# Layer 1's B and C rows: through an HBM scratch and a broadcast DMA, in place of TensorE's spreads

## The diff under test

Layer 1's B and C are copied once to R0 as fp32 (32 rows), stored to two scratch tensors in HBM, and read back pair by pair, each read with a source that repeats the two rows for all 128 partitions: 256 KB for a pair of B rows, 128 KB for a pair of C rows. The targets are four pairs of buffers that layer 0 has finished with. The first four pairs are asked for before the loop's loads of weights, the other four between them, before the weights of steps 13, 15, 18 and 20. VectorE reads the rows from SBUF. The spreads of layer 1, its bf16 split and the tile CS[1] go.

```diff
+LOAD_BC = {13: 4, 15: 5, 18: 6, 20: 7}
...
-        CS = [sb(f"CS{ly}", [3 * BC, L], BF16) for ly in range(2)]
+        CS = sb("CS", [3 * BC, L], BF16)
...
+        scr_b = nc.dram_tensor("rows_b", [DS, L], F32, kind="Internal").ap()
+        scr_c = nc.dram_tensor("rows_c", [DS, OWN], F32, kind="Internal").ap()
+        Brows = [B0s[:, 0], B0s[:, 1], hs[:, 2].rearrange("p h t -> p (h t)"), prod[:, 2].rearrange("p h t -> p (h t)")]
+        Crows = [cz[:, 0], cz[:, 1], yg[:, 0], yg[:, 1]]
+        NBC = len(Brows)
...
+            def store_bc():
+                sp.wait_ge(sm("bc1_rows"), 1)
+                sp.dma_start(scr_b, R0[0:DS]).then_inc(sm("bc1_stored"), 16)
+                sp.dma_start(scr_c, R0[DS:BC, L - OWN:]).then_inc(sm("bc1_stored"), 16)
+                sp.wait_ge(sm("bc1_stored"), 32)
+
+            def load_bc(m):
+                if m < NBC:
+                    sp.wait_ge(sm(("bmul_done", "bmul_done", "cmul0", "ysum0")[m]), (DS - 2, DS - 2, DS - 1, DS - 1)[m])
+                    sp.wait_ge(sm(("cz_moved", "cz_moved", "y0T_ready", "y0T_ready")[m]), (1, 1, NH, NH)[m])
+                else:
+                    sp.wait_ge(sm("bmul1_done"), 2 * (m - NBC + 1))
+                    sp.wait_ge(sm("cmul1"), m - NBC + 1)
+                b = scr_b[2 * m:2 * m + 2].rearrange("n t -> (n t)").unsqueeze(0).broadcast_to([P, 2 * L])
+                c = scr_c[2 * m:2 * m + 2].rearrange("n t -> (n t)").unsqueeze(0).broadcast_to([P, 2 * OWN])
+                sp.dma_start(Brows[m % NBC], b).then_inc(sm(f"ld_bc{m % NBC}"), 16)
+                sp.dma_start(Crows[m % NBC], c).then_inc(sm(f"ld_bc{m % NBC}"), 16)
...
             load_ffn(1)
+            store_bc()
+            for m in range(NBC):
+                load_bc(m)
             for s in range(NGU, STEPS):
+                if s in LOAD_BC:
+                    load_bc(LOAD_BC[s])
                 load_gate_up(s)
...
-                A(CS[1][:], PS[0:3 * BC, xp_bank[1], 0:L], ACT.Copy, scale=0.5).then_inc(sm("bc1_ready1"), 1)
                 act_e.wait_ge(sm("bc_ready0"), 1)
-                A(R0[:], PS[0:3 * BC, xp_bank[1], 0:L], ACT.Copy, scale=0.5).then_inc(sm("bc1_ready1"), 1)
+                A(R0[0:BC], PS[0:BC, xp_bank[1], 0:L], ACT.Copy, scale=0.5).then_inc(sm("bc1_rows"), 1)
...
-            def spread_BC1(k):
-                if k:
-                    pe.wait_ge(sm("bmul1_done"), k)
-                if k and k % 2 == 0:
-                    pe.wait_ge(sm("cmul1"), k // 2)
-                if k % 2:
-                    for i in range(2):
-                        pe.matmul(PS[:, BB, L + i * OWN:L + (i + 1) * OWN], pickrow(DS + k - 1 + i), CS[1][:, L - OWN:], start=True, stop=True)
-                pe.matmul(PS[:, BB, 0:L], pickrow(k), CS[1][:], start=True, stop=True).then_inc(sm("bc1_spread"), 1)
...
                 down(s - LAG)
-                if s + 1 in STATE:
-                    if STATE[s + 1] == 0:
-                        pe.wait_ge(sm("bc_ready1"), 1)
-                        pe.wait_ge(sm("xhi_ready"), 1)
-                    spread_BC1(STATE[s + 1])
...
             make_du(1)
-            split_bc(1)
...
             def bmul1(k):
                 n = DS + k
-                v.wait_ge(sm("bc1_spread"), k + 1)
+                m = k // 2
+                v.wait_ge(sm(f"ld_bc{m % NBC}"), 32 * (m // NBC + 1))
                 v.wait_ge(sm("scan_done"), n - NB + 1)
-                v.tensor_tensor(dBu[:, n % NB], du[1], PS[:, BB, 0:L].unsqueeze(1).broadcast_to([P, NH, L]),
-                                ALU.mult).then_inc(sm("bmul1_done"), 1)
+                row = Brows[m % NBC][:, (k % 2) * L:(k % 2 + 1) * L]
+                v.tensor_tensor(dBu[:, n % NB], du[1], row.unsqueeze(1).broadcast_to([P, NH, L]), ALU.mult).then_inc(sm("bmul1_done"), 1)
...
             def cmul1(m):
                 v.wait_ge(sm("scan_done"), DS + 2 * m + 2)
-                v.wait_ge(sm("bc1_spread"), 2 * m + 2)
+                v.wait_ge(sm(f"ld_bc{m % NBC}"), 32 * (m // NBC + 1))
...
-                    c = PS[:, BB, L + i * OWN:L + (i + 1) * OWN].unsqueeze(1).broadcast_to([P, NH, OWN])
+                    c = Crows[m % NBC][:, i * OWN:(i + 1) * OWN].unsqueeze(1).broadcast_to([P, NH, OWN])
```

More of the change, by code:

```diff
@@ L153, in flamingo_gated_block @@
         du = [sb(f"du{ly}", [P, NH, L])[:] for ly in range(2)]
-        CS = [sb(f"CS{ly}", [3 * BC, L], BF16) for ly in range(2)]
-        warm = CS[0][:]
+        CS = sb("CS", [3 * BC, L], BF16)
+        warm = CS[:]
         R0 = sb("R0", [3 * BC, L])
@@ L668, in spread_B0 @@
                 for i in range(2):
-                    ins = pe.matmul(PS[:, B0, i * L:(i + 1) * L], pickrow(2 * m + i), CS[0][:], start=True, stop=True)
+                    ins = pe.matmul(PS[:, B0, i * L:(i + 1) * L], pickrow(2 * m + i), CS[:], start=True, stop=True)
                 ins.then_inc(sm("bb_ready"), 1)
@@ L676, in spread_C0 @@
                 for i in range(2):
-                    ins = pe.matmul(PS[:, 2 + m % 2, i * L:(i + 1) * L], pickrow(DS + 2 * m + i), CS[0][:], start=True, stop=True)
+                    ins = pe.matmul(PS[:, 2 + m % 2, i * L:(i + 1) * L], pickrow(DS + 2 * m + i), CS[:], start=True, stop=True)
                 ins.then_inc(sm("cc0_ready"), 1)
-            def spread_BC1(k):
-                if k:
-                    pe.wait_ge(sm("bmul1_done"), k)
-                if k and k % 2 == 0:
-                    pe.wait_ge(sm("cmul1"), k // 2)
-                if k % 2:
-                    for i in range(2):
-                        pe.matmul(PS[:, BB, L + i * OWN:L + (i + 1) * OWN], pickrow(DS + k - 1 + i), CS[1][:, L - OWN:], start=True, stop=True)
-                pe.matmul(PS[:, BB, 0:L], pickrow(k), CS[1][:], start=True, stop=True).then_inc(sm("bc1_spread"), 1)
             def ysum(k):
@@ L989, in make_u1, with split_bc @@
                                            op0=ALU.add, op1=ALU.mult).then_inc(sm("u_ready1"), 1)
-            def split_bc(ly):
+            def split_bc():
                 mid, lo = slice(BC, 2 * BC), slice(2 * BC, 3 * BC)
[L994 to L998, removed]
+                v.wait_ge(sm("bc1_ready0"), 1)
+                link(v.tensor_tensor(R0[:], PS[0:3 * BC, xp_bank[0], 0:L], CS[:], ALU.subtract))
+                v.tensor_copy(CS[mid], R0[mid])
+                link(v.tensor_copy(CS[lo], R0[lo]))
+                v.tensor_tensor(CS[lo], R0[lo], CS[lo], ALU.subtract).then_inc(sm("bc_ready0"), 1)
             def take_proj0():
@@ L1003, in take_proj0 @@
                 v.tensor_copy(dtlo[:], PS[3 * BC:XP, xp_bank[0], 0:L]).then_inc(sm("dtlo_ready0"), 1)
-                v.tensor_copy(CS[0][:], PS[0:3 * BC, xp_bank[0], 0:L]).then_inc(sm("bc1_ready0"), 1)
+                v.tensor_copy(CS[:], PS[0:3 * BC, xp_bank[0], 0:L]).then_inc(sm("bc1_ready0"), 1)
             def make_du(ly):
@@ L1070, in _ @@
             take_proj0()
-            split_bc(0)
+            split_bc()
             make_du(0)
```

## The program it belongs to

```python
x_dbl = jnp.einsum('bdl,ed->bel', x, x_proj_w)
dt_low, Bm, Cm = jnp.split(x_dbl, [dt_rank, dt_rank + d_state], axis=1)   # d_state = 16
dt = jax.nn.softplus(jnp.einsum('brl,dr->bdl', dt_low, dt_proj_w) + dt_proj_b[None, :, None])
def step(state, inp):
    d, b, c, u = inp
    dA = jnp.exp(d[..., None] * A)
    state = state * dA + (d * u)[..., None] * b[:, None, :]
    y = jnp.einsum('bdn,bn->bd', state, c)
    return (state, y)
```

## Where the time went without the edit

| what | value |
|---|---|
| median of 3 runs | 192.38 us |
| the profiled execution: time, span of its slowest core | 191.36 us, 189.5 us |
| busy: TensorE, VectorE, ScalarE, GpSimd | 177.5, 147.0, 125.4, 97.5 us |
| read from HBM | 24.18 MB, 128 GB/s over the span |
| VectorE, mean of one: scan L1035, bmul1 L1157, gate L1141 and L1142, weigh L1149 | 1216, 680, 688, 687, 686 ns |
| cmul1 L1168, two ops | 0.75 us |
| ScalarE's copies of B and C, L412 and L414 | 0.38, 0.37 us, at 30.2 and 30.5 us |
| split_bc(1), VectorE | 49.10 to 50.58 us; the first operation on the logits starts at 50.97 |

### One profiled run, no edit

The page is one execution under the profiler, slowest core; times in us unless marked ns, Lnnn a source line. Parts: engine busy times, 40 slices in busy tenths (PEclk is TensorE's granted clock), DMA queues, the critical chain, the costliest instruction groups (busy, mean ns, idle before and its releaser), DMA issues.

```text
span 189.5 us, 3347 instructions; the slowest of 8 cores (189.0 to 189.5 us)
## 1 busy us (share of the span) xinstructions
PE 177.5 (94%) x1176; PEld 154.5 (82%) x1176; DVE 147.0 (78%) x271; ACT 125.4 (66%) x248; POOL 97.5 (51%) x92
## 2 busy tenths in 40 slices
PE   5797999878999999999999999999999999998993
PEld 4674765557899999999999999999999999866672
DVE  0599999997794849989479894888948989266993
ACT  3788899888775766877647876935868522342432
POOL 2129787999217954555845848548587111211100
PEclk9999999999999999999999999999999999999999
DMA  6999991000029975667998666562211100000000
GB/s 160 259 302 322 338 364 45 0 0 0 3 60 233 315 227 166 166 169 167 221 290 213 166 168 169 165 164 59 59 55 55 55 3 2 0 0 3 0 0 28
DMA packets 8671, 24.51 MB, mean 129 GB/s; under 512 B 1352, under 2 KB 1480, under 8 KB 8272
## 3 DMA queue, kind: packets, MB, share of 16 engines
q1 hardware_dynamic: 8368, 23.21, 43.2%
q10 hardware_dynamic: 288, 1.10, 2.1%
HBM read 24.18 MB, written 0.13 MB: 128 GB/s over the span
## 4 chain that ended last, share of the span: by engine, by line
PE 70%; DVE 11%; POOL 8%; issue 5%; ACT 3%; DMA 2%; DVEq 0%; POOLq 0%
PE banks L800 23%; PE banks L812 22%; PE banks L798 12%; POOL dBu L318 5%; PE banks L634 3%; DVE hs L1035 3%; DMA pa<-in_pa 2%; PE banks L781 2%; DVE prod L1047 1%; POOL taps L341 1%; DVE work L980 1%; PE banks L745 1%; PE banks L889 1%; PE banks L689 1%; ACT L417 1%
## 5 line engine op out<-in xcount | busy, mean ns | idle before, releaser
L335 POOL TENSOR_TENSOR wlo<-rawgu,whi 128x512 fp32r<-128x512 f32 x46 | 58.4, 1293 | 35.5 <-ACT whi L439 31.3
L800 PE MATMUL banks<-xsp,whi 128*128 128x256 f32 x368 | 67.0, 283 | 0.0
L800 PEld LDWEIGHTS banks<-xsp,whi 128*128 128x128 f32 x368 | 57.0, 190 | 0.1
L798 PE MATMUL banks<-xsp,wlo 128*128 128x256 f32 x184 | 54.3, 295 | 0.0
L812 PE MATMUL banks<-rawd,work 128*128 128x256 f32 x192 | 44.9, 379 | 0.0
L1035 DVE TENSOR_TENSOR_SCAN hs<-banks,dBu 128x512 f32<-128x512 f32 x32 | 38.8, 1216 | 1.5
L812 PEld LDWEIGHTS banks<-rawd,work 128*128 128x128 f32 x192 | 34.9, 190 | 3.9
L551 ACT ACTIVATE work<-banks 128x512 f32<-128x512 f32 x24 | 14.3, 597 | 35.0 <-PE banks L800 34.3
L798 PEld LDWEIGHTS banks<-xsp,wlo 128*128 128x128 f32 x184 | 35.0, 190 | 1.1
L1141 DVE SCALAR_TENSOR_TENSOR work<-work,banks 128x512 f32<-128x512 f32 x24 | 16.5, 688 | 18.9 <-ACT work L551 18.8
L450 ACT ACTIVATE banks<-delta,Aneg 128x255 f32<-128x255 f32 x64 | 27.7, 466 | 2.6 <-DVE hs L1035 2.5
(11 more groups left out here) (198 smaller groups left out, 211.5 us busy)
## 6 DMA issues: line engine op xcount, KB each, us to landing
rawgu<-in_experts SPq DMA_DIRECT2D x24, 512.0 KB, 5.9
rawd<-in_experts SPq DMA_DIRECT2D x24, 256.0 KB, 3.1
stage<-in_wffn SPq DMA_DIRECT2D x2, 1024.0 KB, 15.1
stage<-in_wffn ACTq DMA_DIRECT2D x1, 1024.0 KB, 7.7
taps<-in_taps SPq DMA_DIRECT2D x1, 640.0 KB, 7.4
pb<-in_pb SPq DMA_DIRECT2D x1, 489.5 KB, 6.7
pb<-in_pb SPq DMA_DIRECT2D x1, 360.0 KB, 4.2
pa<-in_pa SPq DMA_DIRECT2D x1, 257.5 KB, 3.4
```

Source lines behind the costliest of these rows:

```text
L335: pool.tensor_tensor(wlo[:, s % NSP, z], rawgu[:, s % NGU, z], whi[:, s % NSP, z].bitcast(F32), ALU.subtract).then_inc(sm("lo_done"), 1)
L798: pe.matmul(to, l4[:, k, g, f], xsp[:, k, 0], start=(k == 0), stop=False)
L800: ins = pe.matmul(to, h4[:, k, g, f], xsp[:, k, i], start=False, stop=(i == 1 and k == KD - 1))
```

## Forecast, written ahead of the run

TensorE was taken to set the pace of the expert loop, with VectorE keeping up and DMA absorbed. Removing its spreads gave 192.4 - 2.7 = 189.7 us, expected between 188.9 and 191.2; faster by over 0.5% was given 0.83.

## Timing with the edit

Change in run time: +0.47%.

The changed kernel takes 193.16 us (median of 9 runs, 192.68 to 193.85) against 192.48 us before in the same measurement: ratio 1.0047, 95% interval 1.0027 to 1.0066. A second measurement on another chip gave 1.0052 (1.0028 to 1.0076). So it is 0.5% slower, 0.7 to 1.0 us, where 1.4% faster had been forecast.

The account below looks back on a forecast made before the run.

Parts of the forecast that it names:

- its spreads cost 2.7 us of the path: Expert loop, 60 to 160 us: TensorE's two spread lines take 1.8% and 0.9% of the path; removing them saves 2.7 us.
- Reading a row from SBUF costs it nothing: VectorE's products with B and C: 693 ns with both inputs in SBUF, against 680 ns with one from PSUM.
- It should keep up: VectorE's state steps in the loop: about 4.8 and 4.0 us, 8.9 for two, against 9.2 of TensorE.
- the DMA would not hurt: 3 MB more loads, half before the loop, four of 384 KB before expert weights; rounding four steps ahead absorbs 2 us.
- strongest way to the other side: Slow 128-fold row reads delay weights and stall ScalarE over a microsecond at four places: 193.5 us; slower at all given 0.08.

## Afterwards

### Why the prediction was wrong

The forecast was 189.7 us, 1.4% faster; measured was 193.16 us, 0.5% slower. The main cause of the outcome: VectorE's products with B and C now have both inputs in SBUF and stand still while GpSimd works on SBUF beside them; VectorE then comes late to the one PSUM bank of the combination weights, and TensorE waits for it. The place of the row decides between 0.5% slower and 1.5% faster: with the products' row taken from PSUM and all the added DMA kept, the kernel took 190.59 us against 193.36 before, ratio 0.9848, where the changed kernel's was 1.0047 (another chip, against the kernel before there).

- That TensorE paces the loop, and that its spreads cost 2.7 us of the path: right. Without spreads a step takes 4.59 us wherever no combination weights are spread in it, and the two kernels in which VectorE's lateness hardly reached TensorE (row in PSUM; two banks for the combination weights) took 2.8 us less than the kernel before.
- "Reading a row from SBUF costs it nothing", taken from one product with both inputs in SBUF, 693 ns at 12.8 us: this is the step that failed. That one instance had no GpSimd work beside it. In the loop GpSimd subtracts 128x512 tiles, both inputs in SBUF, two in a step, for 2.55 us together. Nine of the sixteen bmul1 took 0.86 to 1.63 us in place of 0.68, and five of the eight pairs of cmul1 1.85 to 2.67 us in place of 0.75. The Trainium skill, page "SBUF — State Buffer", section "Who interferes with whom", says that a VectorE instruction with two SBUF inputs contends with a GpSimd instruction that reads SBUF. Its section "SBUF: two separate sides" says that whichever of the two starts first has the shared pair of ports for the whole instruction, and that the other fully blocks. The trace agrees: each of the nine held bmul1 ends 0.54 to 0.56 us after the GpSimd instruction that it started inside, and where VectorE came first, GpSimd's pair took 2.89 us in place of 2.54.
- "It should keep up", from 8.9 us of VectorE's work for two steps against 9.2 of TensorE: the sum was by 4 us too small over the first four state steps (0.2 + 0.9 for bmul1, 1.1 + 1.9 for cmul1, against before), of which VectorE's idle time before absorbed a part, and it looked at the rate and not at the tightest wait. Before, VectorE had finished step 8 at 90.38 us and TensorE came to overwrite the combination weights at 92.01, a slack of 1.6 us. After, VectorE finished at 93.06, 2.7 us later, and TensorE stood ready at 91.4. It waited 1.83 us there and 0.55 us at step 12. With two banks by turns for these weights and the products still held, the kernel took 190.55 us, ratio 0.9843.
- What the idle stretch did to TensorE's clock was not in the sum at all. All eight cores had the wait; after it, on four of them, the granted clock stood at half, the 1.2 GHz level, for about 3.4 us, and on the slowest core eight matmuls of down took 3.52 us in place of 1.89. Of the four that kept it three ended at 188.9 to 189.3 us, about as before (189.0 to 189.5), and one, which had come to the wait later, at 190.3; those that lost it ended at 190.6 to 191.4, and the slowest core is the metric. With spare matmuls in the wait the kernel took 191.78 us against 193.08 for the changed one on the same chip.
- That the DMA would not hurt: right in effect. The weights landed in 9.5 us rather than 5.9 and ScalarE's waits for them rose from 1.0 to 2.4 us, but with all loads kept and the products' row taken from PSUM the kernel took 190.59 us against 193.36 before. The forecast's strongest way to the other side (slow repeated reads) was not what happened; its time, 193.5 us, came near by chance.

The balance for a core that loses the clock: -2.7 (spreads) + 1.8 + 0.6 (waits) + 1.7 (about 3.4 us, 93.4 to 96.8, at half rate) = +1.4 us; for one that keeps it -0.3. With the wait at step 9 filled with spare matmuls the kernel took 191.78 us against 192.07 before, -0.3 as well. The changed kernel's medians give +0.7 and +1.0, less than +1.4; what makes up that difference was not taken apart.

What stays open: what part bmul1 and cmul1 each have in the lateness was not separated; by their lengths cmul1 has 3.0 of the 4.1 us. With the kernel before left as it was but for these products' row in SBUF, only bmul1 was held, TensorE did not wait, and the kernel took 193.68 us against 193.36. Nor was it tried to keep GpSimd's subtraction out of VectorE's way instead. Why four cores lost the clock after the same wait and four kept it is open too.

One more thing the forecast did not count is order: a load of rows waits in SyncE's queue for cmul1 (held, and over at 80.43 us) ahead of weights, so expert weights that had been asked for at 75.2 us were asked for at 81.3. No wait of TensorE followed from it; the weights are rounded four steps ahead of their use.

### What to carry to other kernels

When an operand moves from PSUM to SBUF, look at what the other inputs are and at what GpSimd does in those microseconds; a duration measured where GpSimd was idle says nothing of it. When work is taken from the pacing engine, follow the engine behind it to the wait with the least slack (here a bank with a single copy) and compare time points there, not rates. A short wait of TensorE can cost nearly as much again by its clock (here 1.7 us after 1.8), on some cores only, and the slowest core counts.

### What the runs showed of the hardware

- A VectorE product over 128x512 with two SBUF inputs that started inside a GpSimd subtraction or addition in SBUF ended 0.54 to 0.56 us after it, nine times of nine (75.60 + 1.61 = 77.21 against 76.65); alone it takes 0.68; where VectorE's came first, GpSimd was held instead (2.89 against 2.54 us for its pair). The scan, with one of its two inputs in PSUM, was 1.20 to 1.23 us with and without GpSimd.
- After 1.83 us without work, in a loop in which TensorE was otherwise busy, some cores had half the clock and others none of it, with the same instructions (granted clock, 93 to 97 us, core 7 and core 4 of one execution):

```profile
93.00:97.00 4.00, 3.79 (x12) 3.20 (x12) 3.84 (x8) 0.81 (x3) 2.11 (x2) 0.57 1.00 273
```

```profile
93.00:97.00 4.00, 4.00 (x29) 3.79 (x28) 3.23 (x6) 0.00 (x0) 1.29 (x2) 1.00 0.62 190
```

- Reads that repeat 2 KB of HBM (two rows) for 128 partitions landed in 6.9 us (median, 256 KB) among weights of 512 KB that took 9.5. In the kernel that kept all of them and lost nothing by them (190.59 us against 193.36) the weights took 9.4.
